# Cross attentions: the maxima of both units subtracted in one phase, and two small copies moved from ScalarE to VectorE

## What was changed

The subtraction of the maxima leaves `turned_scores` and becomes `less_max`, twelve matmuls (eight in layer 1) over the four row groups, after the products of both units. ScalarE takes both exponentials behind it. `m_out` moves from `ST[0]` to `O`, `o_out` from `ST[0]` to `S`; the order of the small transposes and their waits change, and VectorE copies `m_out` and `o_out`. The final layer norm of layer 3 is done one round later, at another place of ScalarE's order (those moved lines are left out below).

```diff
@@ -723,7 +723,7 @@
     sel = (T['sel8'] if spread else T['sel16'])[:, :].rearrange("p (c r) -> p c r", c=NCH)
     last = c.out is not None
     pieces = [(b, 4) for b in range(0, B - 4, 4)] + [(B - 4, 2), (B - 2, 1), (B - 1, 1)] if last else []
-    T0, T1 = -8, B + (7 if last else 4)
+    T0, T1 = -8, B + (6 if last else 3)
     es = ExitStack()
     with es:
         def sb(n, shape, dt=F32):
@@ -770,8 +770,8 @@
         P = ps("P", [128, BANK])
         O = ps("O", [128, BANK])
         OB = O[:, 256:512].rearrange("p (g x) -> p g x", g=2 * NG)
-        m_out = ST[0][:, 1, 384:512].bitcast(BF16)
-        o_out = ST[0][:, 0, 384:512]
+        m_out = O[:, N:N + 64].bitcast(BF16)
+        o_out = S[:, 1, 384:512]
 
         s_clear = sem("zeroed")
         s_xn = sem("normed")
@@ -844,13 +844,15 @@
                     j = 2 * u + g
                     nc.tensor.matmul(ST[u][0:RT, g, t * N:(t + 1) * N], k_of(b, j)[:, c0:c0 + RT], q_of(b, j),
                                      start=(t == 0), stop=False, skip_group_check=True)
+
+        def less_max(b):
             for t in range(NCH):
-                for g in range(2):
-                    j = 2 * u + g
-                    last = nc.tensor.matmul(ST[u][0:RT, g, t * N:(t + 1) * N], sel[KR * j:KR * j + KR, t, :],
+                for j in range(NG):
+                    last = nc.tensor.matmul(ST[j // 2][0:RT, j % 2, t * N:(t + 1) * N], sel[KR * j:KR * j + KR, t, :],
                                             mT[KR * j:KR * j + KR, b % 2, :], start=False, stop=(t == NCH - 1),
                                             skip_group_check=True)
-            last.then_inc(*s_T.up())
+                    if t == NCH - 1 and j % 2:
+                        last.then_inc(*s_T.up())
 
         @block.tensor
         def _(pe):
@@ -858,11 +860,12 @@
             for t in range(T0, T1):
                 if inside(t + 1):
                     pe.wait_ge(*s_mx.at(2 * (t + 1) + 1))
+                    if c.wo and inside(t - 3):
+                        pe.wait_ge(*s_oT.at(t - 2))
                     scores(t + 1, 1)
                 if inside(t):
-                    pe.wait_ge(*s_mT.at(t + 1))
-                    if c.wo and inside(t - 3):
-                        pe.wait_ge(*s_oT.at(t - 2))
+                    if t > 0:
+                        pe.wait_ge(*s_ex.at(2 * t - 1))
                     turned_scores(t, 0)
                 b = t - 1
                 if inside(b):
@@ -871,6 +874,8 @@
                         pe.wait_ge(*s_vz[b // 4 % 2].at(96 * (b // 8 + 1)))
                     else:
                         pe.wait_ge(*s_vf.at(b // 4 + 1))
+                    if inside(t):
+                        pe.wait_ge(*s_mT.at(t + 1))
                     if b > 0:
                         pe.wait_ge(*s_o.at(b))
                     if c.wo and inside(t - 4):
@@ -879,10 +884,10 @@
                         first = i == 0 or VPARTS[i - 1][0] != blk
                         final = i == len(VPARTS) - 1 or VPARTS[i + 1][0] != blk
                         for j in range(NG):
-                            last = nc.tensor.matmul(O[KR * j:KR * j + KR, blk * N:(blk + 1) * N], v_of(b, j, i),
-                                                    E[0:RT, b % 2, j, ch, :], start=first, stop=final,
-                                                    skip_group_check=True)
-                    last.then_inc(*s_pv.up())
+                            last_mm = nc.tensor.matmul(O[KR * j:KR * j + KR, blk * N:(blk + 1) * N], v_of(b, j, i),
+                                                       E[0:RT, b % 2, j, ch, :], start=first, stop=final,
+                                                       skip_group_check=True)
+                    last_mm.then_inc(*s_pv.up())
                 if inside(t + 2):
                     b = t + 2
                     pe.wait_ge(*s_qT.at(b // 4 + 1))
@@ -894,28 +899,29 @@
                     if t > 0:
                         pe.wait_ge(*s_ex.at(2 * t))
                     turned_scores(t, 1)
+                    pe.wait_ge(*s_mT.at(t + 1))
+                    less_max(t)
                 b = t + 1
                 if inside(b):
                     pe.wait_ge(*s_mp.at(b + 1))
-                    if b > 0:
-                        pe.wait_ge(*s_ex.at(2 * b - 1))
-                    nc.tensor.transpose(m_out[:, 0:128], mp[:, b % 2, :, :].rearrange("p j r -> p (j r)"),
+                    if inside(t - 1):
+                        pe.wait_ge(*s_ob.at(t))
+                    nc.tensor.transpose(m_out, mp[:, b % 2, :, :].rearrange("p j r -> p (j r)"),
                                         T['identb'][:, :]).then_inc(*s_M.up())
+                b = t - 1
+                if inside(b):
+                    pe.wait_ge(*s_ob.at(b + 1))
+                    for blk in range(2):
+                        last_mm = nc.tensor.transpose(O[:, 256 + blk * N:256 + (blk + 1) * N],
+                                                      ob[:, b % 2, blk * N:(blk + 1) * N], T['ident'])
+                    last_mm.then_inc(*s_tr.up())
                 b = t - 2
                 if c.wo and inside(b):
                     pe.wait_ge(*s_o.at(b + 1))
-                    if inside(t):
-                        pe.wait_ge(*s_ex.at(2 * t + 1))
-                    elif b > 0:
+                    pe.wait_ge(*s_mx.at(min(2 * (t + 2) + 1, 2 * B)))
+                    if b > 0:
                         pe.wait_ge(*s_oT.at(b))
                     nc.tensor.transpose(o_out, o[:, b % 2, :], T['ident']).then_inc(*s_op.up())
-                b = t - 1
-                if inside(b):
-                    pe.wait_ge(*s_ob.at(b + 1))
-                    for blk in range(2):
-                        last = nc.tensor.transpose(O[:, 256 + blk * N:256 + (blk + 1) * N],
-                                                   ob[:, b % 2, blk * N:(blk + 1) * N], T['ident'])
-                    last.then_inc(*s_tr.up())
                 b = t - 3
                 if c.wo and inside(b):
                     pe.wait_ge(*s_oT.at(b + 1))
@@ -955,36 +961,37 @@
                 nc.scalar.preload_act_table_set('natural_log_exp_and_others')
                 act.wait_ge(*s_eps.at(1))
             for t in range(T0, T1):
-                b = t
-                if inside(b):
-                    act.wait_ge(*s_T.at(2 * b + 1))
-                    if b > 1:
-                        act.wait_ge(*s_pv.at(b - 1))
-                    nc.scalar.activation(E[0:RT, b % 2, 0:2, :, :].rearrange("p j c q -> p j (c q)"),
-                                         ST[0][0:RT, :, 0:NCH * N], ACT.Exp, scale=SCALE).then_inc(*s_ex.up())
...
                 b = t - 1
                 if inside(b):
                     act.wait_ge(*s_pv.at(b + 1))
                     if b > 1:
                         act.wait_ge(*s_tr.at(b - 1))
                     nc.scalar.activation(ob[:, b % 2, :], O[:, 0:2 * N], ACT.Copy).then_inc(*s_ob.up())
-                b = t + 1
-                if inside(b):
-                    act.wait_ge(*s_M.at(b + 1))
-                    if b > 1:
-                        act.wait_ge(*s_T.at(2 * b - 2))
-                    nc.scalar.activation(mT[:, b % 2, :], m_out[:, 0:128], ACT.Copy).then_inc(*s_mT.up())
-                b = t - 2
-                if c.wo and inside(b):
-                    act.wait_ge(*s_op.at(b + 1))
-                    if b > 1:
-                        act.wait_ge(*s_y.at(b - 1))
-                    nc.scalar.activation(oT[:, b % 2, :], o_out, ACT.Copy).then_inc(*s_oT.up())
                 b = t
-                if inside(b):
-                    act.wait_ge(*s_T.at(2 * b + 2))
-                    nc.scalar.activation(E[0:RT, b % 2, 2:4, :, :].rearrange("p j c q -> p j (c q)"),
-                                         ST[1][0:RT, :, 0:NCH * N], ACT.Exp, scale=SCALE).then_inc(*s_ex.up())
+                for u in range(2 if inside(b) else 0):
+                    act.wait_ge(*s_T.at(2 * b + u + 1))
+                    if b > 1 and u == 0:
+                        act.wait_ge(*s_pv.at(b - 1))
+                    nc.scalar.activation(E[0:RT, b % 2, 2 * u:2 * u + 2, :, :].rearrange("p j c q -> p j (c q)"),
+                                         ST[u][0:RT, :, 0:NCH * N], ACT.Exp, scale=SCALE).then_inc(*s_ex.up())
                 if (g := k_group(t)) is not None:
                     act.wait_ge(*s_k.at(g + 1))
                     if g > 1:
...
@@ -1102,7 +1091,7 @@
                     else:
                         pool.wait_ge(*s_xT.at(b // 4 + 1))
                     nc.gpsimd.tensor_tensor(xs, xs, row(c.bias), ALU.add).then_inc(*s_xb.up())
-                for k, b, n in due(t, 8, 4, 3):
+                for k, b, n in due(t, 9, 5, 5):
                     if n == 4:
                         affine(pool, nc.gpsimd, k, n, s_zg, s_zb)
 
@@ -1153,6 +1142,22 @@
                     if b > 1:
                         dve.wait_ge(*s_mp.at(b - 1))
```

(89 more changed lines are left out.)

## The computation

```python
# L1: 8 heads of 16, no output projection
q = (layernorm(x) @ Wq.T + bq); k = (layernorm(ctx) @ Wk.T + bk); v = (layernorm(ctx) @ Wv.T + bv)   # split into heads
probs = softmax(einsum('bhqd,bhkd->bhqk', q, k) / sqrt(16))
x = x + einsum('bhqk,bhkd->bhqd', probs, v)             # heads joined
# L2: 16 heads of 8, with a projection (and a feed-forward block behind it)
probs = softmax(einsum('bhqd,bhkd->bhqk', q, k) * 8 ** -0.5)
x = x + (probs @ v) @ Wo.T + bo
# L3: 16 heads of 8, a projection and a final layer norm
x = x + (probs @ v) @ Wo.T + bo
out = (x - mean) * rsqrt(var + 1e-5) * gamma + beta
```

## Where the time went without the edit

| what | value |
|---|---|
| time, median of 3 (lowest to highest) | 1915.92 us (1912.94 to 1927.62) |
| the profiled execution: its time, its span | 1915.23 us, 1913.4 us |
| TensorE matmul busy | 1757.8 us (92% of the span) |
| VectorE busy | 1246.4 us (65%) |
| ScalarE busy | 1241.8 us (65%) |
| GpSimd busy | 867.6 us (45%) |
| granted TensorE clock, mean | 0.951 of full speed |

### Profiler output for the unedited kernel

How to read it: one execution, slowest core, us unless ns; L and a number is a source line. 1 busy time by engine, 2 the same in 40 slices (tenths; PEclk the granted TensorE clock), 3 DMA queues, 4 the chain that set the end, 5 groups by cost and what they waited for, 6 DMA issues and landing times. The chain is left out here.

```text
span 1913.4 us, 76406 instructions
## 1 busy us (share of the span) xinstructions
PE 1757.8 (92%) x30739; PEld 1329.4 (69%) x30739; DVE 1246.4 (65%) x3218; ACT 1241.8 (65%) x2209; POOL 867.6 (45%) x1852
## 2 busy tenths in 40 slices
PE   3799999999999986999799997999998997999997
PEld 2477776766666663666577765888886775888886
DVE  5699999988778876554477773666662012666765
ACT  3488888887888883332377764666664443677776
POOL 1688887888888863110122222222222222333333
PEclk8799999999999996999799996999998997999999
DMA  7000000000000000000000000000000000011111
GB/s 218 10 9 9 11 10 9 9 10 12 11 12 12 12 9 1 1 0 0 1 3 3 2 3 8 12 10 13 13 9 5 0 0 7 16 24 28 28 24 33
DMA packets 94080, 29.05 MB, mean 15 GB/s; under 512 B 81328, under 2 KB 89584, under 8 KB 93616
## 3 DMA queue, kind: packets, MB, share of 16 engines
q1 hardware_dynamic: 92160, 20.60, 5.2%
q10 hardware_dynamic: 1584, 3.71, 0.6%
HBM read 10.42 MB, written 4.19 MB: 8 GB/s over the span
## 5 line engine op out<-in xcount | busy, mean ns | idle before, releaser
L1092 POOL TENSOR_TENSOR cross_kbd<-cross_kT,consts 128x308 f32<-128x308 f32 (+1 forms) x192 | 117.6, 615 | 534.1 <-PE cross_T L850 527.7
L845 PE MATMUL cross_T<-cross_qT,cross_kbd 32*103 32x128 f32 (+1 forms) x4096 | 321.7, 285 | 0.5 <-ACT cross_oT L982 0.2
L428 ACT ACTIVATE quant_E<-quant_T,qc 128x1024 f32<-128x1024 f32 (+1 forms) x256 | 243.8, 1003 | 71.4 <-PE quant_T L250 36.9
L838 PE MATMUL cross_S<-cross_kbd,cross_qT 32*128 32x308 f32 (+1 forms) x1536 | 278.9, 439 | 6.4 <-DVE cross_mx L1133 4.9
L416 ACT ACTIVATE quant_p<-quant_T,qc 128x1024 f32<-128x1024 f32 (+1 forms) x256 | 258.1, 1013 | 25.1 <-PE quant_T L250 23.4
L588 DVE TENSOR_REDUCE quant_mx<-quant_S 128x8 f32<-128x1024 f32 (+1 forms) x256 | 256.6, 1002 | 10.1 <-PE quant_S L236 8.9
L845 PEld LDWEIGHTS cross_T<-cross_qT,cross_kbd 32*103 32x103 f32 (+1 forms) x4096 | 237.8, 161 | 2.1 <-ACT cross_mT L976 1.0
L1155 DVE TENSOR_REDUCE cross_mx<-cross_S 128x8 f32<-128x616 f32 (+1 forms) x192 | 132.8, 692 | 137.4 <-PE cross_S L838 137.4
L838 PEld LDWEIGHTS cross_S<-cross_kbd,cross_qT 32*128 32x128 f32 x1536 | 119.7, 189 | 117.8 <-issue 112.2
L1133 DVE TENSOR_REDUCE cross_mx<-cross_S 128x8 f32<-128x616 f32 (+1 forms) x192 | 132.3, 689 | 87.3 <-PE cross_S L838 84.8
L882 PE MATMUL cross_O<-cross_E,cross_vz 103*32 103x128 f32 (+1 forms) x5120 | 183.8, 280 | 2.8 <-DVE cross_o L1169 2.7
(11 more groups left out here) (211 smaller groups left out, 4010.5 us busy)
## 6 DMA issues: line engine op xcount, KB each, us to landing
out<-cross_z SPq DMA_DIRECT2D x15, 256.0 KB, 2.3
cross_vz<-cross_vf SPq DMA_DIRECT2D x64, 38.5 KB
quant_kbd<-quant_kT SPq DMA_DIRECT2D x64, 32.0 KB, 1.9
quant_kbd<-quant_kT SPq DMA_DIRECT2D x64, 19.2 KB, 1.8
mats<-in_mats ACTq DMA_DIRECT2D x1, 1216.0 KB, 8.6
cross_vz<-cross_vf SPq DMA_DIRECT2D x32, 26.0 KB
cross_vz<-cross_vf SPq DMA_DIRECT2D x32, 25.5 KB
L_ff_w<-in_L_ff_w ACTq DMA_DIRECT2D x3, 256.0 KB, 16.2
```

The source lines that it names most:

```text
L428: nc.scalar.activation(unit(E, t, u).rearrange("p (j x) -> p j x", j=2), ST[u][0:c.RT, :, 0:c.NCH * N], ACT.Exp, scale=c.scale[0:c.RT]).th ...
L838: last = nc.tensor.matmul(S[:, g, 0:COLS], q_of(b, j), k_of(b, j), start=True, stop=True)
L845: nc.tensor.matmul(ST[u][0:RT, g, t * N:(t + 1) * N], k_of(b, j)[:, c0:c0 + RT], q_of(b, j), start=(t == 0), stop=False, skip_group_check= ...
```

## On the chip

The kernel now needs 1.8% more time.

The changed kernel takes 1958.59 us (median of 4), the kernel before 1917.68 us (median of 4): ratio 1.0183, 95% interval 1.0144 to 1.0221. It is slower by 40.9 us. The profiled executions show the same: spans 1953.4 and 1913.4 us at granted clocks of 0.950 and 0.951, so the clock is not the reason.

The account below looks back on a forecast made before the run. TensorE was taken to bound the three unquantised attentions. From 1916 us, +19 us in the attentions with an output projection and -8 us in the first gave 1927 us, 8 in 10 between 1896 and 1944.

Parts of the forecast that it names:

- TensorE bounds these attentions, and the wait makes it idle: Unquantised attentions: TensorE streams almost without gap; with an output projection, the transpose waits for maxima, idling it about 0.35 us.
- The second half grows by 0.39 us: Attentions with an output projection: the next projection's loads start near 1656.07 instead of 1655.68, 0.39 us later.
- The first half shrinks by 0.24 us: Attentions with an output projection: six subtractions leave the first half of each round, saving their 0.24 us of loading.
- the twelve fit in nearly the time of six: Second half: twelve subtractions on four row tiles load in 0.27 us, six on two in 0.24, adding 0.03.
- Net +0.15 us, 19 us: Attentions with an output projection: half two 0.39 us longer, half one 0.24 shorter; +0.15 us over 128 batches, +19 us.
- The first attention gains 8 us: First attention: 0.20 us saved per batch, perhaps 0.12 remaining because VectorE is nearly full; 64 x 0.12 = 8 us.
- The way to the other side, all maxima ready when TensorE asks, 1879 us: All three attentions: no wait for maxima, only savings left, 37 us, giving 1879 us; chance of over 1% faster 0.19.

## Looking back

### Why the prediction was wrong

The main cause of the 41 us is the new wait of the transposed output for the row maxima, in the two attentions with an output projection. Put alone into the kernel before, that move of the output to the score bank cost 56 us (1976.48 against 1920.74 us); with the output in another bank and no such wait, and all the rest of the change kept, the kernel took 1921.52 us, as before. The merged subtraction gives back part of it, and the first attention loses a little.

The prediction was 1927 us, range 1896 to 1944; the kernel took 1958.59. The way it went was forecast, 11 us slower than the 1916 it started from, but not the size. A round of the two attentions with a projection has two halves on TensorE: scores, products and the value sums, then scores, products, the small transposes and a projection. By the prediction's steps:

- *TensorE bounds these attentions, and the wait makes it idle.* Right. The transpose waits for a reduction that ends 1.63 us into the second half, while TensorE could have taken it soon after 1.2. Everything behind it in TensorE's order stands still too, the next projection, which needs none of it, among it. The Trainium skill, TensorE: Matmul & The Clock Gate, Part 3 "The mechanism", says that matmuls start and end strictly in program order. The trace agrees: the projection never passed the waiting transpose, and it loaded at 1.99 us instead of 1.54.
- *The second half grows by 0.39 us.* The mechanism right, the size low: 0.45. From the reduction's end to the projection's loads the prediction put 0.07 us until the transpose of the output starts and 0.22 for it and the output projection; it took 0.11 and 0.25. The stall did not make the two dearer. From load to load they take 0.29 us (1682.43 to 1682.72), and the same 0.06 + 0.23 us in the kernel before (1655.17 to 1655.23, 1655.45 to 1655.68).
- *The first half shrinks by 0.24 us.* This step failed most in these attentions: it shrank by 0.16 (scores to value sums 1.01 us before, 0.85 after), which is 0.08 x 128 = 10 us of the miss. The duration of the six weight loads was counted as if they stood alone on TensorE. Their first 0.06 us lay beside the products' loads, and when they are gone the gap ahead of the value sums is 0.14 us instead of 0.07. The other part, that the twelve fit in nearly the time of six, held (the next transpose loads at 1.01 us against 1.02, for a forecast of 0.03 more).
- *Net +0.15 us, 19 us.* Measured 0.29 us in the round, 35.5 us over 126 periods: 16 us of the miss.
- *The first attention gains 8 us.* It lost 4, and both terms of this step were wrong. The prediction took 0.20 us a round off TensorE's work and gave 0.08 of it back, because VectorE was nearly full. Outside its wait TensorE saved only 0.08: the stretch from scores to value sums fell from 0.73 to 0.61 us, and the second half grew from 1.74 to 1.78. The loss to VectorE was 0.14: the stretch from the value sums to the next scores grew from 0.645 to 0.782 us. There the scores wait for a chain on VectorE, from the transposes of the sums by way of reciprocal, division, residual sum and statistics to the reduction, and the copy of the maxima now heads that chain. Made twice, the copy cost another 0.15 us a round (3.188 to 3.338). Taking 0.34 us of work off VectorE elsewhere changed nothing (3.186); with residual sum and statistics taken out of the chain as well, the round fell to 2.975 and that stretch to 0.577 us. VectorE was busy 80% of that attention (152.1 of 190 us), so it was not its load but the place in its order that counted. The kernel before waited a little for the same chain, 0.07 us a round.
- *The way to the other side, all maxima ready when TensorE asks, 1879 us.* No run reached it. With the wait gone the time was 1921.52: the transpose in its new place takes 0.26 us a round, where it had taken part in a stream, and the first half gives back only 0.16.

Together: 0.29 x 128 + 0.06 x 64 = 41 us, the measured difference. The prediction's sum had 0.15 x 128 - 0.12 x 64 = 11 us.

### What to carry to other kernels

When a small result moves to another buffer to break one wait, look at who reads or writes that buffer's bank and when the last of them is done, counted from the start of the stage; on an engine that works in order, that time sets the start of everything behind. Price a saved piece by the start of the next phase with and without it, not by its own duration, when it overlaps its neighbour. An engine at 80% can still have no room at one place: follow the chain from the producer's last result to its next wait, and ask of each operation whether it stands in it or behind it.

### What the runs showed of the hardware that was not expected

A single transpose of 128 rows between two phases of row-tiled matmuls took 0.26 us until the next phase's first load (1694.20 to 1694.46); in the stream of small transposes before the change its matmul took 0.12 us until the next began (1655.23 to 1655.35). The wait of a weight load for VectorE's reduction was listed as "issue" and not under VectorE, 0.47 us in each round, and adding that wait alone to the kernel before brought the same 0.47 us with it. GpSimd took 0.79 us for the normed rows (128 x 128, float32) that VectorE wrote in 0.34.
